# Second half's layer-norm tokens turned by DMA transposes in place of TensorE transposes

### Which function is being tuned?

```python
x = x + attention(layernorm(x))      # Wq 4096x4096, Wk and Wv 4096x1024, rope, causal softmax
                                     # over 32 query heads of 128 and 8 key/value heads, then Wo
x = x + ffn(layernorm(x))

def ffn(x):                          # one dense layer, and 16 low-rank updates of rank 16
    out = jnp.einsum('bsd,od->bso', x, W) + bias
    xa = jnp.einsum('bsd,erd->ebsr', x, A)
    return out + jnp.einsum('ebsr,eor,e->bso', xa, Bf, coeffs * scales)
```

### Which lines change?

For tokens of half 1 the TensorE transposes and the ScalarE copies are gone. Each quarter (128x1024, bf16) of a normalised tile is turned by a DMA with `transpose=True`, issued on SyncE, from X1 into RB: 32 such DMAs of 256 KB. In the plan they stand 8 us apart, four for each tile, with the tiles 56 us apart. ScalarE's write of the next tile into X1 waits for all four DMAs of the tile before, and the first matmul of half 1 and the load of half 1's cos and sin into X1 wait for all 32. Half 0 is left as it was.

```diff
@@ ln_tile
-        else:
-            lag = 0.0
+            self.later(t0 + lag * 0.9 + 8.0, "lntr", i, 0)
+            self.later(t0 + lag * 0.9 + 9.2, "lntr", i, 1)
+        else:
             self.put(self.vec, t0 + 6.6, "lnm", i)
             for p in range(4):
                 self.put(self.act, t0 + 7.0 + 1.2 * p, "lnx", i, p)
-        self.later(t0 + (lag * 0.9 + 8.0 if i < 8 else 18.0), "lntr", i, 0)
-        self.later(t0 + (lag * 0.9 + 9.2 if i < 8 else 21.0), "lntr", i, 1)
+                self.put(self.sync, t0 + 13.0 + 8.0 * p, "xd", i, p)
...
@@ emit, kind "lntr"
-            if what[1:] == (15, 1):
-                self.put(self.sync, t + 1.0, "cs", 1)
-                self.put(self.vec, t + 9.0, "sneg", 1)
...
@@ ln_second, i == 15
+                self.put(self.sync, t0 + 46.0, "cs", 1)
+                self.put(self.vec, t0 + 60.0, "sneg", 1)
...
@@ sync_trig
         if H == 1:
-            sp.wait_ge(s["lt"], 32)
+            sp.wait_ge(s["xd"], 16 * 32)
...
+    def sync_transpose(self, sp, i, p):
+
+        s, r = self.s, i - 8
+        dst = self.ln_arena(1)[:, :].rearrange("p (k t) -> p k t", k=32)
+        dst = dst[:, 8 * p:8 * (p + 1), r * 128:(r + 1) * 128]
+        sp.wait_ge(s["xm"], 16 + 4 * r + p + 1)
+        sp.dma_start(dst, self.xnorm(i)[:, p * 1024:(p + 1) * 1024], transpose=True).then_inc(s["xd"], 16)
...
@@ tensor_dense
             if t == 0:
-                pe.wait_ge(s["lc"], 8 * (b + 1) if H == 0 else 32)
+                if H == 0:
+                    pe.wait_ge(s["lc"], 8 * (b + 1))
+                else:
+                    pe.wait_ge(s["xd"], 16 * 32)
...
@@ scalar_ln_norm
-        if i >= 1 and i != 8:
+        if 1 <= i < 8:
             ac.wait_ge(s["lt"], 2 * (i - 1) + p // 2 + 1)
+        elif i > 8:
+            ac.wait_ge(s["xd"], 16 * 4 * (i - 8))
```

More of the change, by code:

```diff
@@ L555, in sync_program @@
                 self.sync_trig(sp, *a)
+            elif kind == "xd":
+                self.sync_transpose(sp, *a)
             elif kind == "kspill":
@@ L843, in tensor_ln @@
         s = self.s
-        if i >= 8:
-            pe.wait_ge(s["xm"], 16 + 4 * (i - 8) + 2 * part + 2)
-        elif part == 0:
+        if part == 0:
             pe.wait_ge(s["xn"], 2 * i + 2)
@@ L1271, in scalar_ln_copy @@
         s = self.s
-        H, r = divmod(i, 8)
-        dst = self.ln_arena(H)[:, :].rearrange("p (k t) -> p k t", k=32)
-        dst = dst[:, 16 * part:16 * (part + 1), r * 128:(r + 1) * 128]
+        dst = self.ln_arena(0)[:, :].rearrange("p (k t) -> p k t", k=32)
+        dst = dst[:, 16 * part:16 * (part + 1), i * 128:(i + 1) * 128]
         src = self.slot(("lntr", i, part)).bitcast(BF16).rearrange("p (k t) -> p k t", k=16)
```

### What did one profiled run look like?

One profiled execution on the slowest core, in us unless ns is written; L12 is line 12 of the kernel. 1 busy time (PEld: TensorE's weight loads), 2 busy tenths in 40 slices (PEclk: granted clock), 3 DMA queues, 4 the chain that ended last, 5 costly groups with the idle time before them and its releaser, 6 DMA issues.

```text
span 3913.8 us, 58965 instructions; the slowest of 8 cores (3906.4 to 3913.8 us)
## 1 busy us (share of the span) xinstructions
PE 3801.8 (97%) x18424; PEld 1770.8 (45%) x18424; DVE 2368.3 (61%) x3859; ACT 1293.8 (33%) x1921; POOL 302.3 (8%) x458
## 2 busy tenths in 40 slices
PE   4999999999999999999999999999989999999999
PEld 2444444444444444444444444444434444444444
DVE  6576667774223388888488888888885223322232
ACT  4344444443111120110166665666663111100000
POOL 0111111110000000000001010101000000000000
PEclk9999999999999999999999999999999999999999
DMA  7333333334666677776523232322224666656664
GB/s 216 71 71 71 63 68 71 71 71 95 152 153 153 141 171 175 184 182 164 100 44 60 49 60 44 60 49 54 50 44 103 151 151 151 142 130 145 152 147 120
DMA packets 124093, 425.47 MB, mean 109 GB/s; under 512 B 14080, under 2 KB 22416, under 8 KB 92560
## 3 DMA queue, kind: packets, MB, share of 16 engines
q0 software_dynamic: 42336, 243.39, 35.2%
q1 hardware_dynamic: 81456, 178.33, 13.1%
HBM read 593.72 MB, written 71.30 MB: 170 GB/s over the span
## 4 chain that ended last, share of the span: by engine, by line
PE 86%; DVE 8%; issue 3%; ACT 2%; DMA 1%; DVEq 0%; POOL 0%; ACTq 0%; SPq 0%; POOLq 0%
PE PS L744 73%; PE PS L812 5%; PE PS L793 5%; DVE BST L940 1%; DVE ACC L1097 1%; DVE ER L1164 1%; ACT ER L1341 1%; DMA RB<-x_tm 1%; PE PS L751 1%; PE PS L750 1%; PE PS L820 1%; DVE TT L996 1%; DVE TT L997 1%; PE PS L854 0%; DVE ACC L1099 0%
## 5 line engine op out<-in xcount | busy, mean ns | idle before, releaser
L744 PE MATMUL PS<-RB,WS 128*128 128x512 bf16 x7296 | 1723.7, 379 | 0.3 <-DVE TT L1121 0.3
L744 PE MATMUL PS<-RA,WS 128*128 128x512 bf16 x7296 | 1680.0, 380 | 7.7 <-ACT RA L1277 4.3
L744 PEld LDWEIGHTS PS<-RA,WS 128*128 128x128 bf16 x7296 | 712.9, 98 | 835.5 <-issue 21.1
L744 PEld LDWEIGHTS PS<-RB,WS 128*128 128x128 bf16 x7296 | 710.4, 98 | 826.6 <-issue 3.2
L1341 ACT ACTIVATE ER<-PS,NEGB 128x1024 bf16<-128x1024 f32 (+2 forms) x640 | 623.3, 983 | 371.0 <-PE PS L793 353.2
L1121 DVE TENSOR_TENSOR TT<-PS,KV 128x512 f32<-128x512 f32 x128 | 88.5, 692 | 500.5 <-PE PS L744 500.4
L812 PE MATMUL PS<-ER,KV 128*128 128x512 bf16 (+3 forms) x1280 | 340.4, 348 | 18.7 <-ACT ER L1341 11.1
L793 PE MATMUL PS<-X,KV 128*128 128x512 bf16 (+3 forms) x1280 | 340.4, 348 | 10.9 <-ACT ER L1341 10.9
L676 POOL DMA_DIRECT2D WS<-wt x228 | 124.2, 545 | 2377.9 <-PE PS L744 1419.3
L1097 DVE TENSOR_TENSOR ACC<-ACC,ER 128x512 f32<-128x512 f32 x384 | 265.5, 691 | 66.4 <-ACT ER L1341 50.2
L1195 DVE SCALAR_TENSOR_TENSOR OC<-X,STAB,PS 128x512 f32<-128x512 f32 x128 | 95.1, 743 | 330.5 <-PE PS L751 321.6
(11 more groups left out here) (93 smaller groups left out, 2216.6 us busy)
## 6 DMA issues: line engine op xcount, KB each, us to landing
WS<-wt POOLq DMA_DIRECT2D x228, 1024.0 KB, 9.8
KV<-x_b SPq DMA_DIRECT2D x128, 256.0 KB, 5.4
xprime<-TT SPq DMA_DIRECT2D x128, 256.0 KB, 5.3
RC<-xprime SPq DMA_DIRECT2D x128, 256.0 KB, 7.5
out_b<-TT SPq DMA_DIRECT2D x128, 256.0 KB, 6.9
RB<-x_tm SPq DMA_DIRECT2D x8, 2048.0 KB, 26.4
KV<-x_tm SPq DMA_DIRECT2D x8, 2048.0 KB, 13.5
ER<-bft POOLq DMA_DIRECT2D x64, 64.0 KB, 10.6
```

The lines of the kernel that those rows point to most:

```text
L744: mm = pe.matmul(out, self.WS[:, w % 3, kc, :], self.col(src, kc, b), start=(kc == 0), stop=(kc == NKC - 1 and t < FFN))
```

### How fast was the old version?

| | before |
|---|---|
| time, median of 3 runs (lowest to highest) | 3914.86 us (3914.63 to 3914.94) |
| the profiled execution's own time | 3915.32 us |
| span of its slowest core | 3913.8 us |
| TensorE busy | 3801.8 us, 97% |
| VectorE busy | 2368.3 us, 61% |
| ScalarE busy | 1293.8 us, 33% |
| chain of waits: share of TensorE, of VectorE | 86%, 8% |
| SyncE's transfer of 256 KB from xprime to RC, median issue to landing | 7.5 us |
| 1480 to 1580 us (in the FFN of half 0): TensorE, VectorE, ScalarE busy | 97.85, 82.54, 18.36 us |
| same stretch: share of the DMA engines, bytes moved | 0.71, 171 GB/s |

### Did it help?

New time over old: 1.022, so slower.

The change made the kernel slower. It took 3997.39 and 4005.70 us, about 4001 us, where the kernel before took 3914.63 to 3914.94 us: a ratio of 1.022, 95% interval 1.0204 to 1.0237.

A forecast was written before the change was run, and what follows sets the result against it. TensorE was taken to bound the kernel in half 0's FFN stage: 3914.9 - 14.4 = 3900.5 us, plus a microsecond or so for late residuals, gave 3901 us, 8 times in 10 between 3896 and 3932 us.

The forecast's parts named there:

- The gain: Half 0's FFN stage: 16 groups of 16 transposes leave TensorE's queue, 0.90 us each, saving 14.4 us.
- The price: SyncE's queue, half 0's FFN stage: 32 added 256 KB transfers take 0.75 us each, 24 us; even 96 us would fit.
- The path: Late residual loads reach TensorE only after VectorE's spare time and one 7.4 us PSUM-bank unit, costing a microsecond or so.
- The forecast's rival: Transposing DMAs hold SyncE's queue or DMA engines, costing TensorE 1.5 us each: 3948 us; any slower outcome had chance 0.25.
- The waits at half 1's start: Start of half 1: waits should be met, the last transfer being planned about 50 us ahead of the stage's end.

### Why was the prediction wrong?

**The main cause of the outcome.** A transposing DMA in flight together with a weight load stalls, and stalls the other transfers with it. On the slowest core one took 26.8 us to issue where one alone takes 1.24 us, and landed after 53.9 us. Residual loads were in flight for up to 43.7 us there, against 14.0 us on that core before; VectorE waited 134.6 us for them instead of 9.0 us, and TensorE stood 87.8 us. With the weight loads of that stage cut to a quarter the changed kernel took 3895.0 us, while the kernel before with the same cut took 3915.6 us; with the same 32 DMAs as plain copies it took 3910.3 us; with the DMAs kept from overlapping the weight loads by waits they landed in 3.4 us in the middle case and the time was 3927.5 us, against about 4001 us for the change as made.

**The gain: TensorE bounds the stage, and 16 groups of transposes leave its queue, 14.4 us.** Right in direction, too small. With the weight loads cut to a quarter in both kernels the change was worth 20.6 us (3915.6 to 3895.0). There TensorE was busy 477.91 us of 480, with 2256 matmuls against 2164 besides the transposes in the kernel before: 92 more, at 0.216 us about 19.9 us of work. The groups themselves took what was forecast, 14.3 us in all. With them went part of TensorE's waits for VectorE, 5.8 us before and 2.1 us after; some 3 us of the gain are not accounted for.

**The price: one transfer takes 0.75 us of all DMA engines at the queue's rate, 24 us in the stage, and even at four times that they would fit beside a load of 0.71.** This is the step that failed. It priced the transfers by bytes and summed them with the load that was there, as if the two did not act on each other. Kept from the weight loads, a transposing DMA is nearly as cheap as the estimate wants: it lands in 3.4 us, and the added time of the queue's packets, an estimate from its share of the span before and after on four cores, is 1.3 to 2.4 us of all engines each, within the four times. On the slowest core of the changed kernel it was 4.4 us each (17.1% of 3995.8 us less 13.9% of 3907.8 us, over 32), what its neighbours on that queue lost included, and even so the sum of shares stayed at 0.95. The Trainium skill's page "Advanced Engine Details and Errata", section "X-Bar Transpose (TRN2)", says that transpose DMAs are as fast as regular ones; the 3.4 us agree, beside 3.4 us for the quickest plain copy of the same bytes, but up to 53.9 us beside the weight loads do not, where plain copies in the same places took up to 22.9 us. During a stop of 45 us the engines moved 60 GB/s, where the same core moved 156 GB/s before, so no sum of shares could have shown it. Averages hid it also because it struck unevenly: two cores ended at 3911 us and one at 3996 us.

**The path: a late residual reaches TensorE only after VectorE's spare time and one unit of the second PSUM bank.** Wrong in the coupling, too. Of TensorE's 87.8 us of waits only 11.2 us were for that bank. 62.3 us were at the small matmul that sums a weight tile's columns, which waits for VectorE's fold; VectorE takes its work in order, and the fold stands behind the addition that waits for the residual. In the kernel before that wait was already there, 3.0 us on the same core. And 14.3 us were at once for the low-rank weights, a transfer that is in neither path.

**The forecast's rival: a transposing DMA holds the queue or the engines for over one unit, 1.5 us of TensorE each, 3948 us.** This is what happened, and it had a chance of 0.25 for any slower outcome. It was the DMA engines more than the queue: with the DMAs issued from ScalarE, and none in SyncE's queue, the time was 4066.1 us, single issues took up to 38.4 us, and a residual load that SyncE had issued in 1.0 us or less landed after up to 66.0 us. The Trainium skill's page "DMA: Bandwidth & Descriptors", section "Issuing engines are not separate DMA queues", says that transfers issued from any engine run on the same 16 DMA engines; that run agrees. The size was twice too small: (4001 - 3900.5) / 32 = 3.1 us for each. Part of it is the clock, which fell to 0.50 (1.2 GHz) when TensorE had stood, so that 32 matmuls took 9.52 us instead of 7.07 us after one stop.

**The waits at half 1's start are met.** Right: TensorE did not wait for the transposing DMAs there. Core 0 issued its last one at 1837.5 us and began half 1's matmuls at 1886.2 us; core 3, late with its whole stage, at 1919.0 and 1972.4 us.

### What carries over to other kernels?

Before work is moved from a busy engine to the DMA engines, look at what else is in flight there at that moment, and not only at their mean share. A transfer of a new kind can hold up loads that it meets, as the transposing DMAs did with the weight loads here; spread over a stage at fixed distances it will meet them. Then follow the late transfer through each in-order queue to every instruction behind it, not only to the one that reads it: here an unrelated fold behind a waiting addition was the longest way, 62.3 of 87.8 us. If such a DMA must stay, it has to be kept clear of those loads by waits on both sides, and the waits have their own price: here the kernel was still 12 us slower than before (3927.5 against about 3915 us).

### What did the runs show of the hardware?

- A transposing DMA of 256 KB from SBUF to SBUF took 1.2 to 3.9 us to issue, 1.24 us in the middle case, and landed in 3.1 to 6.4 us where waits kept every weight load out. Beside weight loads of 2 MB read and 1 MB written it took up to 26.8 us to issue and 53.9 us to land, and the same loads cut to a quarter held it to 6.1 us and 15.2 us.
- The stop is of the DMA engines as a whole: low-rank weights issued from another queue landed after 38.2 us and came 14.3 us too late for TensorE, and the engines moved 60 GB/s over 45 us, where they moved 156 GB/s before.
- The same bytes in a plain copy were issued in 0.6 us in the middle case and in 2.7 us at most, and landed in 22.9 us at most, beside the same weight loads.
- Size alone is not shown to be what does it: a plain load of 2 MB, issued right behind the transposing DMAs from the same queue, was in flight beside 111 of them with no weight load there, and they landed in 6.2 us or less. Four more, issued with such a load ahead of them, took 2.6 us at most to issue and 9.5 us at most to land. The weight loads differ in that they come from GpSimd's queue and turn float32 into bf16. Their size counts as well, as a quarter of it ended the long stops; which of the other two counts was not separated.
- Why the turning form is held up by them was not shown; the traces read here show the stops, not what happens inside the DMA engines.
- Where the stops strike varies: cores with one program and the same data sizes differed by 85 us, where they differed by 7.4 us before, and the slowest was core 3 in the one execution and core 6 in the other.
